# A four-layer WKV and mixture-of-experts kernel: stages between the layers in four parts, rows of two tokens, filler matmuls, gates formed on tokens x experts

## What was changed

Stages: add, sigmoid, r, transpose, copy and logits go in four parts of two tiles. Rows of x, r and the accumulators in SBUF hold two neighbouring tokens per partition (2 KB together in DRAM). Layer 0's t is made by ScalarE without norm_w, which is multiplied in when a block's transposed rows are copied; the add of x and r moves behind the map. The gates are formed on tokens x experts with the mask instead of on the top k. TensorE gets filler matmuls (`keep_busy`) whose result nobody reads: 52 ahead of each stage of layers 1 to 3, 4 and 2 between its parts, 5, 25 and 12 around positions and map of the first layers. At the start u and the first k are loaded first, and the sigmoid of the time factor is formed from Exp. In layer 0 the gates' write is issued ahead of the write of x + r.

```diff
-        def add_up(ve, l):
-
-            for h in range(PARTS):
-                ve.wait_ge(s_accin[h], 32 * l)
-                ve.tensor_tensor(token_part(x_sb, h), token_part(x_sb, h), token_part(acc1, h), ALU.add).then_inc(s_xr, 1)
+        def rows_of(m):
+
+            return m.rearrange("(b p s) d -> p b s d", b=B, s=2)
+
+        def pairs_of(m):
+            return m[:, :, :].rearrange("p (b s) d -> p b s d", s=2)
+
+        def xT_tile(c, j):
+            tiles = NT // PARTS
+            return xT[:, j // tiles, c, j % tiles * P:(j % tiles + 1) * P]
+
+        def add_up(ve, l, h):
+
+            ve.wait_ge(s_accin[h], 32 * l)
+            ve.tensor_tensor(token_part(x_sb, h), token_part(x_sb, h), token_part(acc1, h), ALU.add).then_inc(s_xr, 1)
...
+            sp.dma_start(uu[:, :, :], wkv_u).then_inc(s_u, 16)
+            load_k(Pair(0, 0))
             sp.dma_start(cond_sb, cond.partition_broadcast(P)).then_inc(s_cond, 16)
-            load_k(Pair(0, 0))
-            sp.dma_start(ww[:, :, :], wkv_w).then_inc(s_cond, 16)
-            sp.dma_start(uu[:, :, :], wkv_u).then_inc(s_cond, 16)
+            sp.dma_start(ww[:, :, :], wkv_w).then_inc(s_wk, 16)
...
-            sp.dma_start(x_sb[:, :, :], x.rearrange("(j p) d -> p j d", p=P)).then_inc(s_x, 16)
+            sp.dma_start(pairs_of(x_sb), rows_of(x)).then_inc(s_x, 16)
...
             def write_gates(l):
                 sp.wait_ge(s_gates, l + 1)
-                sp.dma_start(xin_dram[l][0:N, D:].rearrange("(j p) e -> p j e", p=P), gates[:, :, 0:L[l].E]).then_inc(s_gatew, 16)
+                for i in range(2):
+                    sp.dma_start(rows_of(xin_dram[l][0:N, D:])[:, :, i, :], pairs_of(gates)[:, :, i, 0:L[l].E]).then_inc(s_gatew, 16)
...
-                        sp.dma_start(token_part((x_sb, acc1)[q], h), acc_dram[l - 1][q][h * N // PARTS:(h + 1) * N // PARTS, :].rearrange("(j p) d -> p j d", p=P)).then_inc(s_accin[h], 16)
+                        sp.dma_start(token_part((x_sb, acc1)[q], h), acc_dram[l - 1][q][h * N // PARTS:(h + 1) * N // PARTS, :].rearrange("(p s) d -> p s d", s=2)).then_inc(s_accin[h], 16)
...
-                sp.wait_ge(s_xin, PARTS * (l + 1))
-                sp.dma_start(xin_dram[l][0:N, 0:D].rearrange("(j p) d -> p j d", p=P), (sg if l == 0 else r_sb)).then_inc(s_xinw, 16)
+                for h in range(PARTS):
+                    sp.wait_ge(s_xin, PARTS * l + h + 1)
+                    sp.dma_start(xin_dram[l][h * N // PARTS:(h + 1) * N // PARTS, 0:D].rearrange("(p s) d -> p s d", s=2), token_part(sg if l == 0 else r_sb, h)).then_inc(s_xinw, 16)
                 if l == 0:
-                    sp.wait_ge(s_xr0, 1)
-                sp.dma_start(acc_dram[l][0][0:N, :].rearrange("(j p) d -> p j d", p=P), x_sb[:, :, :]).then_inc(s_accw, 16)
-                write_gates(l)
-                for j in range(NT * L[l].shared):
-                    sp.wait_ge(s_shy, shared_base(l) + j + 1)
-                    sp.dma_start(acc_dram[l][1][j * P:(j + 1) * P, :], yb[:, j % YRING, :]).then_inc(s_shw[j % YRING], 16)
-                if l == LAYERS - 1:
-                    break
-                if l == 0:
+                    write_gates(l)
                     for m in range(LAYERS):
                         sp.wait_ge(s_made, m + 1)
                         sp.dma_start(exp_dram[m].rearrange("p (q n) -> p q n", q=4), exp_of[m]).then_inc(s_kept, 16)
+                    sp.wait_ge(s_xr0, 1)
+                sp.dma_start(rows_of(acc_dram[l][0][0:N, :]), pairs_of(x_sb)).then_inc(s_accw, 16)
+                if l > 0:
+                    write_gates(l)
+                for j in range(NT * L[l].shared):
+                    sp.wait_ge(s_shy, shared_base(l) + j + 1)
+                    sp.dma_start(acc_dram[l][1][j // 2 * 2 * P:(j // 2 + 1) * 2 * P, :].rearrange("(p s) d -> s p d", s=2)[j % 2], yb[:, j % YRING, :]).then_inc(s_shw[j % YRING], 16)
+                if l == LAYERS - 1:
+                    break
                 sp.wait_ge(s_emap, l + 1)
                 if l == 0:
                     sp.wait_ge(s_kept, 16 * LAYERS)
...
+            def keep_busy(n):
+
+                for _ in range(n):
+                    pe.matmul(y_ps[1][:, 0:512], ones[:, :], bias_hi[:, 0:512], start=True, stop=True)
 
...
@@ -567,20 +583,19 @@
                 def transpose_x(h):
 
                     pe.wait_ge(*((s_r, h + 1) if l == 0 else (s_xin, PARTS * l + h + 1)))
-                    first, tiles = h * NT // PARTS, NT // PARTS
+                    tiles = NT // PARTS
                     for c in range(C):
-                        for j in range(first, first + tiles):
-                            at = j % (NT // 2)
-                            mm = pe.transpose(xT_ps[j // (NT // 2) * 2 + c][:, at * P:(at + 1) * P], r_sb[:, j, c * P:(c + 1) * P], ident[:, :])
-                        if (first + tiles) % (NT // 2) == 0:
-                            mm.then_inc(s_xtr, 1)
-
-                def logits(half):
-
-                    pe.wait_ge(s_xTa, 4 * l + 2 * half + 2)
-                    for j in range(half * NT // 2, (half + 1) * NT // 2):
+                        for j in range(tiles):
+                            at = (c * tiles + j) * P
+                            mm = pe.transpose(xT_ps[h][:, at:at + P], r_sb[:, h * tiles + j, c * P:(c + 1) * P], ident[:, :])
+                    mm.then_inc(s_xtr, 1)
...
+                def logits(h):
+
+                    pe.wait_ge(s_xTa, PARTS * l + h + 1)
+                    for j in range(h * NT // PARTS, (h + 1) * NT // PARTS):
                         for c in range(C):
-                            mm = pe.matmul(lg_ps[:, j * E:(j + 1) * E], xT[:, c, j * P:(j + 1) * P], gw[l][:, c, :], start=(c == 0), stop=(c == C - 1))
+                            mm = pe.matmul(lg_ps[:, j * E:(j + 1) * E], xT_tile(c, j), gw[l][:, c, :], start=(c == 0), stop=(c == C - 1))
                     return mm
...
                     logits(0)
+                    logits(1)
                     transpose_pair(Pair(0, 2))
                     transpose_pair(Pair(0, 3))
                     transpose_x(2)
                     transpose_x(3)
-                    logits(1).then_inc(s_lg, 1)
+                    logits(2)
+                    logits(3).then_inc(s_lg, 1)
                 else:
                     pe.wait_ge(s_y, F)
+                    keep_busy(52)
                     pe.wait_ge(s_gst, PAIRS_PER_LAYER * (l + 1))
-                    for h in range(PARTS):
-                        transpose_x(h)
                     if l == 1:
                         pe.wait_ge(s_const_dve, 2)
-                    logits(0)
-                    logits(1).then_inc(s_lg, 1)
+                    transpose_x(0)
+                    for h in range(1, PARTS):
+                        if h < 3:
+                            keep_busy([4, 2][h - 1])
+                        transpose_x(h)
+                        logits(h - 1)
+                    logits(PARTS - 1).then_inc(s_lg, 1)
...
+                if l == 1:
+                    keep_busy(5)
...
                 mm.then_inc(s_pos, 1)
+                if l < 2:
+                    if l == 0:
+                        pe.wait_ge(s_split, 7)
+                    keep_busy(25)
...
                 mm.then_inc(s_hotu, 1)
+                if l < 2:
+                    keep_busy(12)
...
+                    sc.wait_ge(s_xr0, 1)
...
-            def sigmoids(l):
-                for h in range(PARTS):
-                    sc.wait_ge(*((s_x, 16) if l == 0 else (s_xr, PARTS * (l - 1) + h + 1)))
-                    sc.activation(token_part(sg, h), token_part(x_sb, h), ACT.Sigmoid).then_inc(s_sg, 1)
+            def sigmoid(l, h):
+                sc.wait_ge(*((s_x, 16) if l == 0 else (s_xr, PARTS * (l - 1) + h + 1)))
+                sc.activation(token_part(sg, h), token_part(x_sb, h), ACT.Sigmoid).then_inc(s_sg, 1)
 
...
-            def copy_xT(l, q):
-                sc.wait_ge(s_xtr, 4 * l + q + 1)
-                sc.activation(xT[:, q % 2, (q // 2) * 512:(q // 2) * 512 + 512], xT_ps[q][:, :], ACT.Copy).then_inc(s_xTa, 1)
-
+            def copy_xT(l, h):
+                sc.wait_ge(s_xtr, PARTS * l + h + 1)
+                sc.activation(xT[:, h, :, :], xT_ps[h][:, :].rearrange("p (c n) -> p c n", c=C), ACT.Copy).then_inc(s_xTa, 1)
+
+            sc.wait_ge(s_u, 16)
+            exps(Pair(0, 0))
             sc.wait_ge(s_tfsum, 1)
-            sc.activation(tf[:, :], tf[:, :], ACT.Sigmoid).then_inc(s_tf, 1)
-            sc.wait_ge(s_cond, 48)
+            sc.activation(tf[:, :], tf[:, :], ACT.Exp, scale=-1.0).then_inc(s_tf, 1)
+            sc.wait_ge(s_wk, 16)
             sc.activation(ww[:, :, :], ww[:, :, :], ACT.Exp).then_inc(s_dec, 1)
             sc.wait_ge(s_dec, 1)
             sc.activation(ww[:, :, :], ww[:, :, :], ACT.Exp, scale=-1.0).then_inc(s_dexp, 1)
-            exps(Pair(0, 0))
             exps(Pair(0, 1))
...
+            sc.wait_ge(s_rstd, 1)
```

(147 more changed lines are left out.)

12 lines of the change are left out of this document (4 added, 8 removed).

## The computation

```python
def cond(r, k, v, w, u, time_emb):            # k = v = fside
    tf = sigmoid(sum(time_emb, -1)); decay = exp(-exp(w)) * (0.5 + 0.5 * tf)
    ek, ekv = exp(min(k, 30)), exp(min(k, 30)) * v
    nf, df = forward scans of ekv, ek;  nb, db = backward scans
    euk = exp(min(u + k, 30))
    g = (nf + nb - ekv + euk * v) / max(df + db - ek + euk, 1e-8) * (0.8 + 0.2 * tf)
    return sigmoid(r) * g
# ffn, layer: experts, top k, hidden, shared expert
# 0: 16, 4, 256, no   t = x * rsqrt(mean(x*x) + 1e-5) * norm_w; logits = t @ gate_w.T + gate_b; clipped SwiGLU on t with biases
# 1:  8, 2, 256, no   logits from the normalised, scaled x; gelu(gate) * up on x; gates * per_expert_scale
# 2: 16, 2, 176, yes  experts chosen by logits + expert_bias, gates from the softmax of the logits alone
# 3:  8, 2, 512, yes  logits = x @ gate_w
# gates: softmax over the chosen logits; out = sum of gate * expert(x) (+ shared(x))
```

## Baseline

| | |
|---|---|
| time, median of 3 runs | 810.79 us (809.3 to 816.04) |
| profiled execution: time, span | 808.72 us, 806.8 us |
| TensorE busy | 598.2 us (74%), mean granted clock 0.909 |
| VectorE, ScalarE, GpSimd busy | 415.4, 286.6, 359.1 us |
| TensorE busy from 275 to 285 us (between layers 0 and 1) | 0.00 us |
| TensorE busy from 415 to 425 us (between layers 1 and 2) | 0.00 us |
| TensorE busy from 575 to 585 us (between layers 2 and 3) | 0.08 us |

### Profiler output for the unedited kernel

The page is one execution under the profiler, slowest core; times in us unless marked ns, Lnnn a source line. Parts: engine busy times, 40 slices in busy tenths (PEclk is TensorE's granted clock), DMA queues, the critical chain, the costliest instruction groups (busy, mean ns, idle before and its releaser), DMA issues.

```text
span 806.8 us, 10307 instructions
## 1 busy us (share of the span) xinstructions
PE 598.2 (74%) x2440; PEld 377.9 (47%) x2452; DVE 415.4 (51%) x851; ACT 286.6 (36%) x726; POOL 359.1 (45%) x282
## 2 busy tenths in 40 slices
PE   0033169999999441888937978989569999999991
PEld 0023035666666331455525545555254656665660
DVE  6997947776767144677806346557035112121221
ACT  4322424444444241344425334445323222221220
POOL 3201046788887403177740417678503202434332
PEclk9999999999999855899977979799859999999996
DMA  7990664766655553588754357676593201222217
GB/s 245 431 303 9 242 234 81 174 130 140 132 115 93 104 188 114 98 244 236 191 111 137 108 157 188 163 194 160 74 396 119 66 26 28 44 51 41 46 20 183
DMA packets 72981, 117.32 MB, mean 145 GB/s; under 512 B 13008, under 2 KB 57648, under 8 KB 71776
## 3 DMA queue, kind: packets, MB, share of 16 engines
q1 hardware_dynamic: 49120, 83.31, 30.7%
q0 software_dynamic: 23808, 33.35, 24.0%
HBM read 80.76 MB, written 35.87 MB: 145 GB/s over the span
## 4 chain that ended last, share of the span: by engine, by line
PE 34%; DMA 12%; issue 5%; POOL 5%; DVE 3%; SPq 1%; ACT 1%; ACTq 0%; POOLq 0%; DVEq 0%
PE ps L702 14%; PE ps L725 6%; DMA acc_dram<-yb,idx_map 6%; PE ps L600 5%; DMA xg<-xin_dram,idx_map 4%; POOL acc_dram L525 3%; PE ps L617 3%; DMA route<-acc_dram 2%; POOL xg L516 2%; PE ps L713 2%; PE ps L683 2%; PE ps L583 1%; SPq L387 1%; PE ps L574 1%; DVE route L963 1%
## 5 line engine op out<-in xcount | busy, mean ns | idle before, releaser
L525 POOL DMA_INDIRECT acc_dram<-yb,idx_map x124 | 204.4, 1648 | 204.6 <-ACT yb L926 164.8
L702 PE MATMUL ps<-arena,tT 128*128 x588 | 270.4, 591 | 0.8 <-issue 0.2
L516 POOL DMA_INDIRECT xg<-xin_dram,idx_map x124 | 129.7, 1046 | 74.5 <-DVE idx_map L1182 37.9
L725 PE MATMUL ps<-arena,aT 128*128 (+1 forms) x588 | 157.0, 392 | 0.0
L702 PEld LDWEIGHTS ps<-arena,tT 128*128 128x128 f32 x588 | 110.6, 199 | 79.3 <-issue 71.4
L725 PEld LDWEIGHTS ps<-arena,aT 128*128 128x128 f32 (+1 forms) x588 | 101.9, 195 | 20.2 <-issue 11.8
L898 ACT ACTIVATE s<-ps 128x256 f32<-128x256 f32 (+2 forms) x124 | 50.3, 406 | 161.9 <-PE ps L702 161.8
L963 DVE TENSOR_TENSOR act<-s,ps 128x176 f32<-128x176 f32 (+2 forms) x85 | 40.0, 470 | 120.9 <-ACT s L898 73.5
L926 ACT ACTIVATE yb<-ps,xg 128x256 f32<-128x256 f32 x124 | 58.7, 474 | 102.5 <-PE ps L725 91.5
L683 PE MATMUL ps<-ident,xg 128*128 128x128 f32 x248 | 52.1, 294 | 37.1 <-DMA xg<-xin_dram,idx_map 25.3
L713 PEld LDWEIGHTS ps<-ident,act 128*128 128x128 f32 (+1 forms) x294 | 39.6, 141 | 58.2 <-issue 54.2
(11 more groups left out here) (163 smaller groups left out, 684.6 us busy)
## 6 DMA issues: line engine op xcount, KB each, us to landing
arena<-in_w SPq DMA_DIRECT2D x18, 768.0 KB, 5.8
arena<-in_w SPq DMA_DIRECT2D x4, 3072.0 KB, 20.0
arena<-in_w SPq DMA_DIRECT2D x17, 480.0 KB, 6.9
route<-exp_dram SPq DMA_DIRECT2D x24, 256.0 KB, 4.4
arena<-in_w SPq DMA_DIRECT2D x1, 6144.0 KB, 20.4
xin_dram<-route SPq DMA_DIRECT2D x4, 1024.0 KB, 4.6
acc_dram<-x_sb SPq DMA_DIRECT2D x4, 1024.0 KB, 7.5
exp_dram<-arena SPq DMA_DIRECT2D x4, 1024.0 KB, 9.2
```

The source lines that it names most:

```text
L516: pool.indirect_dma_start(out=xg[:, q, 0:ly.row], out_offset=None, in_=xin_dram[l], in_offset=bass.IndirectOffsetOnAxis(ap=idx_map[:, r:r ...
L525: pool.indirect_dma_start(out=acc_dram[l][q], out_offset=bass.IndirectOffsetOnAxis(ap=idx_map[:, r:r + 1].bitcast(U32), axis=0), in_=yb[:, ...
L702: mm = pe.matmul(to[:, 0:w], tT[:, g % 2, c, :], W[l][:, bass.ds(e, 1), w1_at(c) + o:w1_at(c) + o + w].rearrange("p o n -> p (o n)"), star ...
L725: mm = pe.matmul(y_ps[g % 2][:, 0:D], aT[0:w, g % 2, j, :], W[l][0:w, bass.ds(e, 1), w2_at(j):w2_at(j) + D].rearrange("p o n -> p (o n)"), ...
```

## On the chip

Change in run time: -2.8%.

The changed kernel takes 789.12 us (median of 4 runs) where the kernel before takes 810.04, also from 4 runs: a ratio of 0.9717 (95% interval 0.9652 to 0.9783). The profiled execution took 790.45 us with a span of 788.7 us, 18.1 us under the span before.

What follows compares the result with a forecast made beforehand. Bound taken: four stages between expert loops, chains of short VectorE, TensorE and ScalarE steps while other engines wait. Start, layer 0 and stages sum to about 26 us, fillers add about 8, partly swallowed by scatter-held loops: 780 us, range 766 to 795.

Steps and rivals of the forecast that it cites:

- The start: Ahead of layer 0: u loaded first and no sigmoid table put the first products ahead of the decay; about 3 us gained.
- Layer 0's stage: Layer 0's routing: t rows to ScalarE, logits in four parts, gates without two long reductions; some 6.5 us gained.
- Stages of layers 1 to 3: Only the last part's multiply, transposes and logits follow the last add: 4 to 5 us in layers 1, 2; about 7 in 3.
- The fillers: If the clock holds, layer 3's first shared matmuls and first blocks of layers 0 and 1 speed up: about 8 us.
- Loops hardly touched: Expert loops: the change hardly touches them and acts on the four stages between; no size given.
- split copy of a block's rows: Layer 0's expert loop: the split activation hides behind TensorE, so no cost; in the adverse case it costs in 47 blocks.
- The way to the other side: Three stages: half-clock fillers take 22 us, end 5 us after the r's; with further costs 820 us; slower by over 1%: 0.03.

## Looking back

### Why the prediction was right on the time, and where its sum was not

The kernel was forecast at 780 us (766 to 795) and took 789.12, a ratio of 0.9717 (0.9652 to 0.9783) to before's 810.04. So about 30 us of gain were forecast and 21 came; the width of the range covered two terms that missed. The main cause of the gain is shown: the three stages between layers, from the last add of x and the accumulators to the map of slots, fell from 76.68 to 60.21 us, 16.5 us of the 18.1 us by which the profiled span fell. It takes both halves of the change, the stage's work in four parts (each part's add, r, transpose and logits ahead of the next part's) and the filler matmuls ahead of it. With all filler matmuls left out the stages took 69.95 us and the kernel 802.75 us (0.9895); with the fillers but the old order (all adds, all r's, all transposes, all logits) 68.38 us and 809.06 us (0.997); with neither 75.72 us and 803.09 us (0.9868). The stage times are one profiled execution each, and four kernels with the same stages and the same fillers ahead of them ranged over 3.1 us (57.1 to 60.2). The whole times of the three kernels that lack a half differ in another order than their stages; what made the one with fillers and the old order the longest is open.

- **The start, forecast 3 us: 1.4.** The first scan went from 11.35 to 9.97 us. The first products did come ahead of the decay, but the sum of the condition's rows now starts at 6.13 us, when they have landed (5.57 before), and the time factor made from Exp needs an add and a reciprocal more ahead of the decay.
- **Layer 0's stage, forecast 6.5 us: 5.6.** The map came 6.93 us earlier, 1.38 of them from the start. The t rows leaving VectorE and the gates' shorter chain were the right steps: by the timelines 3.8 us are gained between the mean square and the first use of the logits, and 1.8 us from there to the map. The logits in parts gained at most 0.5 us: the last 16 of their matmuls took 3.6 us as before. The add of x and r, moved behind the map, gained 0.6 us here, for with it back in its old place the map came at 95.34 and not 94.73 us. Next to that add GpSimd's small root took 3.58 us, and 1.67 without it, but the logits soon ended the wait anyway.
- **Stages of layers 1 to 3, forecast 4 to 5 twice and about 7, from the four-part order: 4.6, 5.8 and 6.0.** The sizes were nearly right, and that was luck: the forecast gave all of it to the order and put the fillers' gain elsewhere. Without fillers the order brought 5.8 us, of the 16.5. At half clock TensorE needed 2.46 us for a part where at full clock it needs about 1.5, and the adds come every 2 us or faster, so the work piles up behind the last add. The reverse holds as well: with fillers and the old order TensorE stood idle for 5.3 us behind them until the first transpose, and the granted clock was down to 0.50 from 289 to 291 us, so the order in parts also keeps the clock that the fillers held. The forecast read the logits ahead of layer 1 in the kernel before as half clock; they were so only until 294.2 us, and at 1.00 for the 3.3 us from there to their end.
- **The fillers, forecast 8 us more in first blocks and shared matmuls: this is the step that failed.** The first up matmuls of layers 0 and 1 still ran at half clock, 3.62 us for four; layer 3's first shared matmuls went from 6.13 to 5.09 us and not to 3.53. The fillers' gain is inside the stages, 7.3 us alone and 9.7 on top of the order, so the forecast's 24 us for order and fillers together (about 16 and 8) came as 16.5. The granted clock was 1.00 from 284 to 299 us with them and 0.50 without. Leaving out the 5, 25 and 12 fillers inside the routing of layers 0 and 1 changed nothing (788.02 us, 0.9706).
- **Loops hardly touched: wrong for layer 0, and the largest loss.** Of the 6.93 us head start at the map, 2.24 were left at the first up matmul and 0.35 at the last block's output. Moving the 2.27 us add of x and r behind the map put it beside GpSimd's issue of the second gather: 3.49 us, where it took 2.02 before. With the add in its old place the issue took 2.02 us again and the first up matmul came at 105.77 us (107.20 in the changed kernel, 109.44 before). The rest is argued from the trace and was not taken apart: the loads of the next pair are issued at 99.96 us and so beside the gathers, where before they were issued at 106.95 us, behind them, and the 1 MB write of x and r went out at 99.47 us and not at 81.46. The DMA engines were busy 94% of the time from 100 to 108 us; in the kernel before it was 47% from 104 to 106 us and 29% from 106 to 108. The forecast called the split copy of a block's rows hidden. With one copy the loop took 163.07 us, with the split copy 163.9 to 165.3 in six executions, so it may cost about 1 us; that is not shown.
- **The way to the other side, fillers at half clock that end after the r's are ready, did not happen:** TensorE was at full clock when they began, and they took 11.17 us, the 11 us forecast.

The Trainium skill ("SBUF — State Buffer", section "SBUF: two separate sides") says that VectorE and GpSimd share one pair of ports under an exclusive lock, which a VectorE instruction takes in a two-port mode, or with two inputs in SBUF against a GpSimd instruction that reads SBUF, and that a GpSimd-issued DMA cannot write its descriptors while a two-port instruction runs. The trace agrees in kind: the second gather's issue ended at 100.76 us, 0.12 us after VectorE's two instructions beside it, while such an issue takes 0.95 us alone. The moved add has both inputs in SBUF, so the place to look for its cost was beside the gathers' issue.

Against the forecast's 26 us for start, layer 0 and stages, to which it added 8 for the fillers, the profiled execution shows, with the fillers' share in the last term, 1.38 + 5.55 + 16.47 = 23.4 us, less 6.6 us given back in layer 0; the remaining 1.3 us are small differences in the other loads and loops. What is left open: the loops of layers 1 and 2, which the change leaves alone, took 199.9 to 205.7 us together over eight profiled executions of eight kernels, and the shortest two are those of before and of the changed kernel. Part of that is a gather that lands late, after which the clock falls (with the add put back, TensorE waited 4.3 us for one in layer 2, and the granted clock was 0.50 behind it); what decides on it was not tested. It is as large as several terms of the forecast, and it may be why the whole times of the experiments rank less well than their stages. Putting the add back early, for one, brought layer 0's last output 2.05 us forward and no gain in the whole (791.55 us, 0.9788).

### What to carry to other kernels

Cutting a stage into parts pays only as far as every engine finishes a part before the next one arrives, so price a part at the clock that the engine will really have: here TensorE at half clock was too slow for the loads, and either order or fillers alone took less than half of the gain. Here the fillers that paid stood in the idle time right ahead of a stage and ended 0.6 to 2.7 us before its first transpose (other numbers of them were not tried); those around positions and map brought nothing. An order that makes TensorE wait behind the fillers loses part of what they give. A term moved "off the path" has to be looked up in its new place: the 2.27 us add cost 0.6 us where it stood, and in its new place it lengthened the issue of the gather that everything waits for next.

### What the runs showed of the hardware

- The half clock outlasted work. Without fillers TensorE was busy with matmuls for 5.00 of 5.00 us from 289 to 294 us (transposes and logits 8 columns wide) and for 3.18 us of the next 5, and the granted clock stayed at 0.50. In the kernel before, with the same matmuls in another order, TensorE was busy from 290 us on and the granted clock rose to 1.00 at 294.2 us.
- The granted clock fell in a busy stretch too: in the changed kernel four transposes took 0.66 us at 581 us and 0.88 at 582.24, and 16 logit matmuls right after took 3.42 us where 1.91 us was usual; the granted clock was 0.50 from 583 to 589 us. In the kernel without the inner fillers, whose instructions ahead of layer 3 are the same, it stayed at 1.00 (1.91 us for the 16) and the stage took 20.23 and not 23.49 us.
- A gather issued from GpSimd took 0.95 us alone, 2.02 us beside one 1.27 us VectorE instruction, and 3.49 us beside 2.27 and 1.27 us of them.
- An eight-column pow on GpSimd took 1.67 us alone and 3.58 us beside a 2.28 us VectorE add of two tensors in SBUF.
